# Decoder layer on one core: the self-attention pipeline put in another order, with the output projection in another PSUM bank

### What is the reference?

```python
def _L0_attn_ref(x, w_qkv, w_o):          # 32 query heads, 8 key heads, head size 16
    qkv = x @ w_qkv
    ...                                    # split in xq, xk, xv; rotary embedding on xq, xk
    scores = jnp.einsum('bhsd,bhtd->bhst', xq, keys) * scale
    ...                                    # causal mask
    probs = jax.nn.softmax(scores, axis=-1)
    out = jnp.einsum('bhst,bhtd->bhsd', probs, values)
    ...
    return out @ w_o
...
x = _layernorm(x + _L0_attn_ref(x, L0_attn_w_qkv, L0_attn_w_o), axis=-1)
x = _layernorm(x + _L0_xattn_ref(x, ctx_4096, ctx_4096, ...), axis=-1)
x = _layernorm(x + _L0_ffn_ref(x, ...), axis=-1)     # 16 experts, 4 for each token, and a shared one
```

### What was edited?

On PE the fourth projection chunk goes ahead of the first `pv` half and of `pass2(2)`. The output projection `w_o` goes ahead of `pass1(3)`, and is written to `out_a` instead of `score[0]`; it waits for the copy of `pv`'s first half out of `out_a`, no longer for the last exponentials, and `turn_pv` of the next step waits for the residual sum that reads it. The first of the five `turn_qk` goes ahead of `turn_max`. On DVE `o_lo` goes ahead of `maximum(2)`, `low_parts` ahead of `maximum(3)`, the layernorm statistics behind `qkT_copies`, and the two full copies of `qkT_copies` ahead of some of the half-precision ones. On POOL `rotate` goes ahead of the third mask.

```diff
--- before.py
+++ after.py
@@ -525,8 +525,6 @@
 
                 if u == 0:
                     pe.wait_ge(max_rows, 32 * b + 32)
-                    if not isinstance(b, int) or b > 1:
-                        pe.wait_ge(y1_ready, b - 1)
                 if u > 0 or not isinstance(b, int) or b > 0:
                     pe.wait_ge(exp_done, 4 * b + u)
                 for a in (0, 1):
@@ -553,6 +551,8 @@
             def turn_pv(b, half):
 
                 pe.wait_ge(pv_copied, 2 * b + half + 1)
+                if half == 0 and (not isinstance(b, int) or b > 0):
+                    pe.wait_ge(y1_ready, b)
                 for r in range(REP):
                     t = pe.transpose((out_a, out_b)[half][:, 128 * r:128 * r + 128], pv_sb[half][:, r], ident[:])
                 t.then_inc(pv_turned, 1)
@@ -571,12 +571,10 @@
                 if isinstance(b, int) and b == 0:
                     pe.wait_ge(wo_hi_ready, 1)
                     pe.wait_ge(wo_lo_ready, 1)
-                if isinstance(b, int) and b == B - 1:
-                    pe.wait_ge(y1_ready, B - 1)
-                else:
-                    pe.wait_ge(exp_done, 4 * b + 8)
+                if not (isinstance(b, int) and b == B - 1):
+                    pe.wait_ge(pv_copied, 2 * b + 3)
                 for c in range(KC):
-                    last = split_product(score[0], oT_hi[:, c], oT_lo[:, c], wo_hi[:, c], wo_lo[:, c], c == 0, c == KC - 1)
+                    last = split_product(out_a[:], oT_hi[:, c], oT_lo[:, c], wo_hi[:, c], wo_lo[:, c], c == 0, c == KC - 1)
                 last.then_inc(wo_done, 1)
 
             pe.wait_ge(consts_ready, 4)
@@ -602,27 +600,28 @@
                     pass1(b + 1, 1)
                 if ahead:
                     qkv_chunk(b + 2, p, 2)
+                    qkv_chunk(b + 2, p, 3)
                 if this:
                     pv(b, p, 0)
                     pass2(b, p, 2)
-                if ahead:
-                    qkv_chunk(b + 2, p, 3)
                 if past:
                     turn_o(b - 1)
                 if after:
                     pass1(b + 1, 2)
                 if this:
                     pass2(b, p, 3)
+                if past:
+                    w_o(b - 1)
                 if after:
                     pass1(b + 1, 3)
-                if past:
-                    w_o(b - 1)
                 if this:
                     pv(b, p, 1)
+                if ahead:
+                    turn_qk(b + 2, 0)
                 if after:
                     turn_max(b + 1)
                 if ahead:
-                    for r in range(5):
+                    for r in range(1, 5):
                         turn_qk(b + 2, r)
 
             def proj_sums_step():
@@ -668,7 +667,7 @@
                     pe.wait_ge(xq_lo_ready, b + 1)
                     pe.wait_ge(keys_lo_ready, b + 1)
                 if isinstance(b, int) and b == 0 and t < 2:
-                    pe.wait_ge(y1_ready, B)
+                    pe.wait_ge(exp_done, 4 * B)
                 else:
                     pe.wait_ge(xsub_done, 4 * b + t - 1)
                 n = slice(128 * t, 128 * t + 128)
@@ -951,18 +950,28 @@
 
             def qkT_copies(b, p):
 
-                for r in range(5):
-                    dst = kT[p][:] if r == 0 else qT[p][:, 4 * r - 4:4 * r]
+                def part(r):
+                    return kT[p][:] if r == 0 else qT[p][:, 4 * r - 4:4 * r]
+
+                def full(r):
+                    dve.wait_ge(qkT_turned, 5 * b + r + 1)
+                    dve.tensor_copy(part(r).rearrange("k r s -> k (r s)"), turn[1][:]).then_inc(qkT_by_dve, 1)
+
+                def half(r):
                     if r % 2:
-                        dve.wait_ge(qkT_turned, 5 * b + r + 1)
-                        dve.tensor_copy(dst.rearrange("k r s -> k (r s)"), turn[1][:]).then_inc(qkT_by_dve, 1)
                         dve.wait_ge(qkT_by_dve, 2 * b + r // 2 + 1)
                     else:
                         dve.wait_ge(qkT_by_act, 3 * b + r // 2 + 1)
-                    if r == 0:
-                        dve.tensor_copy(kT_half[:], dst.bitcast(F32)).then_inc(halves_ready, 1)
-                    else:
-                        dve.tensor_copy(qT_half[:, 4 * r - 4:4 * r], dst.bitcast(F32)).then_inc(halves_ready, 1)
+                    dst = kT_half[:] if r == 0 else qT_half[:, 4 * r - 4:4 * r]
+                    dve.tensor_copy(dst, part(r).bitcast(F32)).then_inc(halves_ready, 1)
+
+                full(1)
+                half(0)
+                half(1)
+                full(3)
+                half(2)
+                half(3)
+                half(4)
 
             def maximum(b, u):
                 dve.wait_ge(pass1_done, 8 * b + 2 * u + 2)
@@ -997,7 +1006,9 @@
             def residual1(b, p):
                 dve.wait_ge(wo_done, b + 1)
                 dve.wait_ge(x_loaded[p], 8 * (b - p) + 16)
-                dve.tensor_tensor(y1[:], score[0], x_in[:, p], ALU.add).then_inc(y1_ready, 1)
+                dve.tensor_tensor(y1[:], out_a[:], x_in[:, p], ALU.add).then_inc(y1_ready, 1)
+
+            def statistics1(b):
                 dve.wait_ge(y1_ready, b + 1)
                 dve.bn_stats(bn6[:], y1[:]).then_inc(stats, 1)
                 dve.wait_ge(stats, b + 1)
@@ -1028,15 +1039,15 @@
                     x_lo(b + 3, 1 - p)
                 if ahead:
                     rope_products(b + 2, p)
-                if after:
-                    maximum(b + 1, 2)
                 if past:
                     o_lo(b - 1)
                 if after:
+                    maximum(b + 1, 2)
+                if ahead:
+                    low_parts(b + 2)
+                if after:
                     maximum(b + 1, 3)
                     maxima_parts(b + 1)
-                if ahead:
-                    low_parts(b + 2)
                 if isinstance(b, int) and b == B:
                     cross_weights_low()
                 if past:
@@ -1044,6 +1055,7 @@
                 if ahead:
                     qkT_copies(b + 2, p)
                 if past:
+                    statistics1(b - 1)
                     x1_write(b - 1)
                 if isinstance(b, int) and b == -1:
                     dve.wait_ge(wo_hi_ready, 1)
@@ -1728,11 +1740,12 @@
 
             def step(b, p):
                 if inside(b):
-                    for u in range(3):
-                        mask_probs(b, u)
+                    mask_probs(b, 0)
+                    mask_probs(b, 1)
                 if inside(b + 2):
                     rotate(b + 2)
                 if inside(b):
+                    mask_probs(b, 2)
                     mask_probs(b, 3)
                 if inside(b - 1):
                     rstd_1(b - 1)
```

### What does the profiler show before the change?

How to read it: one execution, slowest core, us unless ns; L and a number is a source line. 1 busy time by engine, 2 the same in 40 slices (tenths; PEclk the granted TensorE clock), 3 DMA queues, 4 the chain that set the end, 5 groups by cost and what they waited for, 6 DMA issues and landing times.

```text
span 772.5 us, 11825 instructions
## 1 busy us (share of the span) xinstructions
PE 591.7 (77%) x2966; PEld 405.3 (52%) x2982; DVE 418.2 (54%) x878; ACT 263.2 (34%) x493; POOL 175.7 (23%) x209
## 2 busy tenths in 40 slices
PE   3688889898668777588865443898888969997694
PEld 3555555554345554356532332676666747776231
DVE  3565676756337888857874753443443436322143
ACT  3143433434213444413442003343443546332000
POOL 0022333323212333301555250000000000000772
PEclk9777999999786979998787866899999999999699
DMA  6010100000003200710112185325536444332673
GB/s 225 13 52 16 30 25 5 15 17 15 16 1 123 97 14 14 249 77 1 55 55 110 64 317 191 136 83 178 175 94 230 163 165 163 109 97 80 180 236 129
DMA packets 31907, 77.49 MB, mean 100 GB/s; under 512 B 5506, under 2 KB 7172, under 8 KB 30212
## 3 DMA queue, kind: packets, MB, share of 16 engines
q1 hardware_dynamic: 25028, 41.46, 15.8%
q0 software_dynamic: 6848, 35.66, 13.5%
HBM read 47.74 MB, written 29.10 MB: 99 GB/s over the span
## 4 chain that ended last, share of the span: by engine, by line
PE 47%; DVE 12%; issue 11%; DMA 10%; POOL 8%; SPq 5%; ACT 5%; ACTq 1%; DVEq 0%; POOLq 0%
PE pair L458 7%; PE pair L459 6%; PE pair L460 5%; DMA xs_in<-dispatched 4%; DMA w_raw<-in_experts 3%; PE pair L848 2%; PE qkv_ps L458 2%; POOL gathered L1828 2%; PE qkv_ps L460 2%; PE qkv_ps L459 2%; SPq L411 2%; PE out_a L458 2%; PE pair L496 2%; PE pair L534 2%; ACT probs L1483 1%
## 5 line engine op out<-in xcount | busy, mean ns | idle before, releaser
L458 PE MATMUL pair<-w_lo,xsT_hi 128*128 (+1 forms) x160 | 70.7, 442 | 11.2 <-DVE w_lo L1314 8.9
L459 PE MATMUL pair<-w_hi,xsT_lo 128*128 (+1 forms) x160 | 66.4, 415 | 0.0
L460 PE MATMUL pair<-w_hi,xsT_hi 128*128 (+1 forms) x160 | 66.3, 414 | 0.0
L1719 POOL TENSOR_SCALAR_AFFINE_SELECT probs<-probs 128x1024 f32<-128x1024 f32 x32 | 36.1, 1128 | 94.3 <-ACT probs L1483 94.3
L1314 DVE TENSOR_TENSOR w_lo<-w_raw,w_hi (+1 forms) x72 | 45.5, 686 | 21.1 <-ACT w_hi L1614 20.0
L969 DVE TENSOR_REDUCE neg_max<-pair 128x8 f32<-128x1024 f32 x32 | 39.1, 1222 | 30.2 <-PE pair L512 30.2
L1381 DVE TENSOR_TENSOR z<-silu_g,pair 128x256 f32<-128x256 f32 x39 | 16.4, 421 | 70.0 <-ACT silu_g L1666 69.6
L1745 POOL TENSOR_TENSOR xprob<-xprob,xrec 128x512 f32<-128x512 f32 x32 | 33.4, 1050 | 88.9 <-DVE xrec L1104 88.8
L1766 POOL DMA_DIRECT2D w_raw<-in_experts x11 | 6.1, 553 | 174.4 <-issue 174.4
L1614 ACT CAST w_hi<-w_raw (+1 forms) x72 | 39.9, 620 | 16.5 <-DMA w_raw<-in_experts 13.1
L458 PEld LDWEIGHTS pair<-w_lo,xsT_hi 128*128 128x128 f32 x160 | 32.1, 201 | 23.7 <-issue 17.8
(11 more groups left out here) (331 smaller groups left out, 1416.4 us busy)
## 6 DMA issues: line engine op xcount, KB each, us to landing
w_raw<-in_experts POOLq DMA_DIRECT2D x11, 1536.0 KB, 7.2
xs_in<-dispatched SPq DMA_DIRECT2D x41, 256.0 KB, 2.7
slot_results<-y_sb SPq DMA_DIRECT2D x38, 256.0 KB, 2.0
dispatched<-zeros SPq DMA_DIRECT2D x17, 256.0 KB, 2.9
slot_results<-zeros SPq DMA_DIRECT2D x16, 256.0 KB, 2.3
xT<-in_xT SPq DMA_DIRECT2D x8, 256.0 KB, 2.7
x_in<-in_x SPq DMA_DIRECT2D x8, 256.0 KB, 2.7
ctxT<-in_ctxT SPq DMA_DIRECT2D x8, 256.0 KB, 2.7
```

Of the source, the lines that this page charges most:

```text
L458: pe.matmul(out, stat_hi, mov_lo, start=start, stop=False)
L459: pe.matmul(out, stat_lo, mov_hi, start=False, stop=False)
L460: return pe.matmul(out, stat_hi, mov_hi, start=False, stop=stop)
L1719: pool.affine_select(out=pr, in_=pr, pattern=[[0, 2 * REP], [1, 128]], compare_op=ALU.is_ge, fill=0.0, base=0, channel_multiplier=-1).then ...
```

### What were the times without the change?

| | |
|---|---|
| time, median of 3 runs | 774.47 us (770.26 to 776.51) |
| the profiled execution | 774.1 us, span 772.5 us |
| PE busy over the span | 591.7 us (77%) |
| DVE, ACT, POOL busy | 54%, 34%, 23% |
| 120 to 140 us, one stretch of the pipeline | PE 17.65 us busy of 20, DVE 15.14, ACT 8.37, POOL 5.65; granted clock 1.00 |
| `maximum`, L969, x32 | mean 1222 ns |
| exponentials, L1483, x32 | mean 1030 ns |
| mask, L1719, x32 | mean 1128 ns |

### What did the forecast say?

TensorE was taken to set the pace in the first 220 us, with only waits moving: about +2.5 us over five full steps, about 2.5 us given back by the first two and second-last, so 774 us, range 765 to 782 us.

### Faster or slower?

Slower: a run takes 0.6% more time than it did.

The changed kernel took 779.77 us, median of 20 runs (775.26 to 782.77), against 774.54 us for the kernel before in 20 runs beside it (770.26 to 780.28). The ratio is 1.006, with a 95% interval of 1.0041 to 1.0079: 5.2 us slower. The profiled execution took 781.65 us, its span is 780.0 us against 772.5 us.

What follows compares the result with a forecast made beforehand.

Steps and rivals of the forecast that it cites:

- TensorE sets the pace, and only waits move: First 220 us: TensorE busy 17.65 of 20 us; work unchanged, only the some 2.4 us of waits per 21 us step can move.
- The waits of 1.25 us behind the third maximum and 0.36 us for the mask go: Last first scores lose 1.25 us, in most steps, first value product 0.36 us; about 2.2 us a step open to gain.
- The output projection stands 0.95 us for the low part: Ahead of last first scores, projection waits about 0.95 us; earlier fourth chunk ends third exponential and output's high part later.
- The first turned heads wait 0.3 us, the keys' copy costs 1.1 us, the step grows by 0.5 us: Step's end: fourth maximum covered only by second value product; first turn waits 0.3 us, keys' copy costs turned heads 1.1 us.
- Waits gained less waits lost, +0.5 us a step, is what a step grows by: Per step 2.2 us gained, 2.7 us lost with the later DMA: +0.5 us, about +2.5 us over five full steps.
- The first two steps and the second-last give back 2.5 us: First two lack an output projection, second-last no longer waits for the last exponentials; together they return about 2.5 us.
- The strongest way to slower: the maxima's chain exposed in full, 783 us: Maxima's chain fully exposed: 1.2 us more in each of six steps and its tail, 783 us; slower by over 1%: 0.16.

### Why was the prediction wrong?

The prediction was no change: 774 us, from 765 to 782 us. Measured were 779.8 us against 774.5 us, in the range, but a loss of 0.6% clear of the measurement's uncertainty (ratio 1.0041 to 1.0079).

**Main cause.** The output projection was put ahead of the last first scores. There TensorE waits for the low part of the attention output, and the fourth maximum, which the projection used to cover, stands open at the end of the step. TensorE's work at the end of a step is sparse (0.62 to 0.70 busy for 3 us), and the granted clock fell to 0.50 (1.2 GHz) in each of the four full steps behind 94 us, where it had fallen in every second one, and for 6.8 us at a time instead of 3.4 us. They took 95.7 us instead of 89.0 us, with TensorE busy 86.5 us instead of 79.0 us and idle 9.2 us instead of 10.0 us. Of these 6.7 us the clock made about 5.4 us, and the longer chain of waits would have made 1.3 us at the full clock (four times 0.33); this split is an estimate from the length of a step that keeps the clock, 21.90 us in the changed order and 21.57 us in the old. In one trace of the changed kernel such a step of 21.90 us was followed by one with nearly the same waits that lost the clock and took 24.46 us. With the projection back in its old place the kernel took 775.9 us, with all the rest of the change left in; with that one move alone in the old kernel it took 791.0 us, as the low parts of the rotated heads then also wait behind the fourth maximum.

That the clock makes the steps longer is shown. That the sparse ends make it fall is supported, and not settled. With small matmuls whose results nobody reads ("fillers") put into TensorE's waits, it fell in 2 of 12 full steps of three traces; in one trace of the kernel before and two of the changed kernel, without them, it fell in 9 of 12. With the larger set of fillers in the changed order all four steps kept it and took 21.9 us on average. But it also fell behind a stretch that fillers had kept at least 0.93 busy, it stayed in the kernel before behind one that was 0.60 to 0.95 busy, and what starts a fall in one step and not in the next stays open.

**Point by point.**

- *TensorE sets the pace, and only waits move.* The waits moved as forecast, but the time was not in them: the same 2966 matmuls kept TensorE busy 9.4 us longer over the whole span.
- *The waits of 1.25 us behind the third maximum and 0.36 us for the mask go.* They did.
- *The output projection stands 0.95 us for the low part.* It stood 0.89 us, and for the reason given: the third exponential (130.91 us, 1.03 us long) ran ahead of the high part (131.82 us). But the earlier chunk is not needed for it: with the projection moved alone the wait was 0.90 us, as the rotary products then held the low part up on VectorE.
- *The first turned heads wait 0.3 us, the keys' copy costs 1.1 us, the step grows by 0.5 us.* The waits were 0.35 us and 0.68 us, so the keys' copy was priced too high. At the full clock the step grew by 0.3 us (21.90 against 21.57 us), near the sum.
- *Waits gained less waits lost, +0.5 us a step, is what a step grows by.* This is the step that failed: the clock has no term in the sum. All durations were taken at the full clock. The old order's steps alternated already, 21.6 and 23.0 us, which the same trace showed. In the new order, with waits of 0.89, 0.35 and 0.68 us towards the end of a step, the clock was down for 6.8 us in each of the four. The steps grew by 1.7 us on average (95.7 less 89.0, over four), not by 0.5 us.
- *The first two steps and the second-last give back 2.5 us.* They gave nothing; no row had been given for this term. `pass2` of the second sequence, behind the two steps without a projection, began 0.6 us later (70.45 against 69.89 us), and that of the third, one full step on, 0.7 us later (94.71 against 94.02 us). The second-last step took 23.42 us instead of 21.03 us, at a granted clock of 0.64 instead of 0.84. The wait for the last exponentials (1.22 us) did go, but the clock was low from 189.0 to 206.1 us, and the turn of the maxima now waits 0.80 us.
- *The strongest way to slower: the maxima's chain exposed in full, 783 us.* It named the right move, but priced it as waits alone.

The forecast of 774 us lay 5.8 us under the result. That the change stayed within 1%, as held most likely, was luck in so far as its main part, some 5.4 us by the clock, stood in no term.

In the two profiles the cross-attention began 10.4 us later (0.7 ahead of the four steps, 6.7 in them, 2.4 in the second-last step, 0.6 behind it), and the spans differ by 7.5 us: 2.2 us of it came back inside cross-attention, at a granted clock of 0.88 against 0.87, and the rest behind it. What gave them back stays open. The executions of the changed kernel fall in two groups, eight from 775.3 to 777.0 us and twelve from 779.0 to 782.8 us. The granted clock goes with it, 0.869 on average over the eight and 0.859 over the twelve; in which steps it differs is not shown, as both traces (781.7 and 779.9 us) are of the longer ones. A smaller set of fillers left the median at 779.6 us although its profiled execution took 775.2 us, so one trace of it said little. With the larger set the median was 777.1 us, 0.2% over the kernel before (interval -0.1% to 0.5%).

The Trainium skill, on its page "TensorE: Matmul & The Clock Gate", section "A second HAM failure mode: psum-queue depth-cycling", tells of a bf16 kernel that cycles through PSUM banks, in which TensorE idles briefly between groups of matmuls, and often enough for its clock to go back and forth. This float32 kernel's trace shows the same pattern: between 124 and 141 us no wait of TensorE in the changed kernel was longer than 0.89 us, and the clock fell to 0.50 behind them.

### What carries over to other kernels?

When steps of one kernel have the same work and different lengths (here 21.6 and 23.0 us), look at the granted clock in each before you add up waits: here a step grew by 0.3 us at the full clock, and by 1.7 us with what the clock did. Before a long block of matmuls is moved ahead, ask what it covered: here 2.8 us of projection hid, in its old place, a maximum of 1.23 us and its parts. And judge such a change by more than one trace, since executions of one kernel lay 7 to 10 us apart.

### What was not expected of the hardware?

- Matmuls whose results nobody reads made the kernel faster: the old order with them in its waits took 772.5 us against 774.9 us (ratio 0.9946 to 0.9997).
- The clock did not come back when TensorE got dense again, but some time later: in the changed kernel it was at 0.50 from 141.2 to 148.0 us with TensorE busy in nearly all of it; in the kernel before, from 116.7 to 120.1 us.
- Nearly the same waits did not always cost the clock. In the second trace of the changed kernel one end of a step, with waits of 0.68 and 0.18 us, kept it, and the next, with 0.69 and 0.30 us, lost it; the steps behind them took 21.90 and 24.46 us.
